# Graph convolution with residual layer norm: edge sums by a running pass of VectorE over 256 windows, in place of sum matmuls

**Profile.** The page is one execution under the profiler, slowest core; times in us unless marked ns, Lnnn a source line. Parts: engine busy times, 40 slices in busy tenths (PEclk is TensorE's granted clock), DMA queues, the critical chain, the costliest instruction groups (busy, mean ns, idle before and its releaser), DMA issues.

```text
span 3117.4 us, 59892 instructions
## 1 busy us (share of the span) xinstructions
PE 3072.6 (99%) x18198; PEld 3018.5 (97%) x18198; DVE 2201.3 (71%) x4678; ACT 1540.0 (49%) x2551; POOL 782.8 (25%) x791
## 2 busy tenths in 40 slices
PE   7799999999999999999999999999999999999998
PEld 2799999999999999999999999999999999999998
DVE  8667777777677777776777777767777776777775
ACT  8344444444444444444444444444444444444444
POOL 0322222222222222222222222222222222222221
PEclk9899999999999999999999999999999999999999
DMA  1244444444444444444444444444444444444442
GB/s 72 81 130 125 128 127 126 129 130 132 127 127 128 126 126 130 130 130 127 128 125 128 127 129 133 127 127 130 127 125 129 130 132 127 127 127 126 128 129 94
DMA packets 214254, 388.43 MB, mean 125 GB/s; under 512 B 100204, under 2 KB 100721, under 8 KB 214217
## 3 DMA queue, kind: packets, MB, share of 16 engines
q10 hardware_dynamic: 56256, 153.63, 18.9%
q1 hardware_dynamic: 114184, 157.40, 13.7%
q0 software_dynamic: 43792, 77.15, 9.4%
HBM read 311.10 MB, written 154.00 MB: 149 GB/s over the span
## 4 chain that ended last, share of the span: by engine, by line
PE 98%; DVE 1%; issue 0%; ACT 0%; DMA 0%; SPq 0%; DVEq 0%; POOL 0%; POOLq 0%; ACTq 0%
PE o_ps L790 53%; PE o_ps L796 26%; PE sum_ps L769 9%; PE z_ps L778 8%; PE z_ps L734 2%; DVE hot_hi L485 0%; DMA g_w<-source_weight,index 0%; DVE inverse L529 0%; ACT o_t L416 0%; DVE z_t L652 0%; ACT gh_t L394 0%; DMA window<-edge_list 0%; SPq L253 0%; ACT L373 0%; DVE y_t L668 0%
## 5 line engine op out<-in xcount | busy, mean ns | idle before, releaser
L790 PE MATMUL o_ps<-w_hi,zh_t 128*128 128x384 f32 x4692 | 1206.7, 338 | 0.0
L790 PE MATMUL o_ps<-w_lo,zh_t 128*128 128x384 f32 x4692 | 1204.2, 338 | 0.0
L400 ACT CAST zh_t<-z_ps 128x768 fp32r<-128x768 f32 x391 | 313.6, 802 | 1528.3 <-PE z_ps L778 1528.3
L659 DVE TENSOR_TENSOR zl_t<-z_ps,zh_t 128x768 fp32r<-128x768 f32 x391 | 374.4, 958 | 794.0 <-ACT zh_t L400 794.0
L312 POOL DMA_INDIRECT g_t<-in_x_dram,index x391 | 390.2, 998 | 2150.2 <-DVE gl_t L637 2067.7
L796 PE MATMUL o_ps<-w_hi,zl_t 128*128 128x384 f32 x4692 | 888.4, 338 | 0.0
L790 PEld LDWEIGHTS o_ps<-w_hi,zh_t 128*128 128x128 f32 x4692 | 857.2, 188 | 0.0
L790 PEld LDWEIGHTS o_ps<-w_lo,zh_t 128*128 128x128 f32 x4692 | 853.9, 188 | 0.0
L796 PEld LDWEIGHTS o_ps<-w_hi,zl_t 128*128 128x128 f32 x4692 | 829.7, 188 | 0.0
L316 POOL DMA_INDIRECT g_w<-source_weight,index x391 | 389.5, 996 | 132.3 <-issue 132.0
L416 ACT ACTIVATE o_t<-y_t,shift,rstd 128x768 f32<-128x768 f32 x391 | 398.7, 1020 | 8.1 <-DVE shift L688 8.1
(11 more groups left out here) (86 smaller groups left out, 944.7 us busy)
## 6 DMA issues: line engine op xcount, KB each, us to landing
x_t<-in_x_dram SPq DMA_DIRECT2D x390, 384.0 KB, 3.7
out_dram<-o_t ACTq DMA_DIRECT2D x390, 384.0 KB, 2.9
window<-edge_list SPq DMA_DIRECT2D x391, 1.0 KB, 2.5
g_t<-in_x_dram,index POOLq DMA_INDIRECT x391, 3.4
g_w<-source_weight,index POOLq DMA_INDIRECT x391, 2.9
w_raw<-in_W_dram SPq DMA_DIRECT2D x1, 2304.0 KB, 10.7
bias<-in_b_dram SPq DMA_DIRECT2D x1, 384.0 KB, 11.4
x_t<-in_x_dram SPq DMA_DIRECT2D x1, 240.0 KB, 3.6
```

Of the source, the lines that this page charges most:

```text
L659: dve.tensor_tensor(zl_t[:, k, :, :].rearrange("p c n -> p (c n)"), z_flat, zh_t[:, k, :, :].rearrange("p c n -> p (c n)").bitcast(F32), A ...
L790: nc.tensor.matmul(o_ps[k][:, h, 0:HALF], zh_t[:, k, c, :], part[:, c, h * HALF:(h + 1) * HALF], start=(c == 0 and part is w_hi), stop=False)
```

**Timings so far.**

| what | value |
|---|---|
| median of 3 runs | 3119.07 us (3117.46 to 3119.32) |
| profiled execution: its span | 3117.4 us, mean granted clock 0.994 |
| TensorE busy | 3072.6 us, 99% |
| VectorE busy | 2201.3 us, 71% |
| ScalarE busy | 1540.0 us |
| GpSimd busy | 782.8 us |
| four sum matmuls of a tile, share of the chain that ended last | 9% |
| transposes, share of that chain | 8% |
| product with W, share of that chain | 53% + 26% |
| DMA | 388.43 MB, mean 125 GB/s |

**Task.**

```python
# x (50000, 768), src and dst (25000,) sorted by dst, W (768, 768), b (768,)
loop = jnp.arange(n)
src, dst = concatenate([src, loop]), concatenate([dst, loop])
deg = segment_sum(ones_like(dst), dst, n)          # edges into a node, plus one
norm = rsqrt(deg)[src] * rsqrt(deg)[dst]
h = x @ W
out = segment_sum(h[src] * norm[:, None], dst, n) + b
x = layernorm(x + out)
```

**Patch.** Node n is now handled at partition n // 391 and tile n % 391, so that each partition holds 391 neighbouring nodes, and its edges are one contiguous stream, since they are sorted by destination. The stream of each partition is loaded once, 256 edges long. Window j is the j-th edge of every partition. For each window GpSimd gathers the rows and the weights, ScalarE scales them in place, and VectorE adds them to the running sum of the window before, or starts afresh where the destination changes (`scan`). The result is stored to DRAM (`window_sums`), and for each tile the last sum of each node is gathered from there (`gather_sums`). The window passes run nine ahead of the tiles and are over after 256. The sum matmuls and the split of the gathered rows are gone, z no longer reads PSUM, and the transposes have two PSUM buffers. z is now in units that make `inverse` the later factor. If a partition's sums come later than the windows allow, the general path is taken, as before for other conditions.

```diff
-    ROUNDS = (TILES - HEAD - 8) // UNROLL
+    LOOPS = ((7, 39), (247, 15), (347, 6))
+SCAN_AHEAD = 9
+GATHER_AHEAD = 12
+WINDOWS = 256
+    window_sums = nc.dram_tensor("window_sums", (WINDOWS * P, D), F32, kind="Internal").ap()
...
@@ sync
-                sp.dma_start(x_t[0:rows, t.slot(XR), :], x[bass.ds(t.n * P, rows), :]
+                sp.dma_start(x_t[0:rows, t.slot(XR), :], x[bass.ds(t.n, rows, TILES), :]
...
-            def load_window(t):
...
+            def store_sums(j):
+                sp.wait_ge(scan_ready, j.n + 1)
+                sp.dma_start(window_sums[bass.ds(j.n * P, P), :], a_t[:, j.slot(AR), :]
+                             ).then_inc(a_out[j.slot(AR)], 16)
...
+            def step(t):
+                if (t + SCAN_AHEAD).exists(WINDOWS):
+                    store_sums(t + SCAN_AHEAD)
+                if (t + 4 - XR).exists(TILES) and (t + 4).exists(TILES):
+                    load_x(t + 4)
...
@@ gpsimd
+            def gather_edges(j):
+                if j.off % 3 == 0:
+                    take_sources(j)
+                gather_rows(j)
+                gather_weights(j)
+
+            def gather_sums(t, taken):
+                at_least(pool, z_ready, (t - GR).n + 1)
...
+                j = t + LEAD - 1
+                if j.exists(WINDOWS):
+                    pool.wait_ge(a_out[j.slot(AR)], 16 * (j.round(AR) + 1))
...
+                rows = node_sums if taken else window_sums[0:windows_read(t) * P, :]
+                at = sum_ring[:, t.slot(6):t.slot(6) + 1]
                 pool.indirect_dma_start(out=g_t[:, t.slot(GR), :], out_offset=None, in_=rows,
...
+                def step(t):
+                    if (t + GATHER_AHEAD).exists(WINDOWS):
+                        gather_edges(t + GATHER_AHEAD)
+                    if (t + 3).exists(TILES):
+                        gather_sums(t + 3, taken)
...
@@ scalar
-            def gathered_high(t):
-                act.wait_ge(g_in[t.slot(GR)], 32 * (t.round(GR) + 1))
-                at_least(act, sum_ready, (t - 2).n + 1)
-                nc.scalar.activation(gh_t[:, t.slot(2), :], g_t[:, t.slot(GR), :], ACT.Copy,
-                                     scale=g_w[:, t.slot(GR):t.slot(GR) + 1]).then_inc(gh_ready, 1)
+            def scale_rows(j):
+                k = j.slot(HR)
+                act.wait_ge(h_in[k], 32 * (j.round(HR) + 1))
+                nc.scalar.activation(h_t[:, k, :], h_t[:, k, :], ACT.Copy, scale=h_w[:, k:k + 1]
+                                     ).then_inc(scaled_ready, 1)
...
-                act.dma_start(out[bass.ds(t.n * P, rows), :], o_t[0:rows, t.slot(OR), :]
+                act.dma_start(out[bass.ds(t.n, rows, TILES), :], o_t[0:rows, t.slot(OR), :]
...
@@ vector
-            def gathered_low(t):
...
-            def select(t):
...
+            def scan(j):
+                k = j.slot(AR)
+                dve.wait_ge(scaled_ready, j.n + 1)
+                at_least(dve, scan_ready, j.n)
+                at_least(dve, a_out[k], 16 * j.round(AR))
+                dve.scalar_tensor_tensor(out=a_t[:, k, :], in0=a_t[:, (j - 1).slot(AR), :],
+                                         scalar=keep[:, bass.ds(j.n, 1)], in1=h_t[:, j.slot(HR), :],
+                                         op0=ALU.mult, op1=ALU.add).then_inc(scan_ready, 1)
...
             def make_z(t):
                 dve.wait_ge(x_in[t.slot(XR)], 16 * (t.round(XR) + 1))
-                dve.wait_ge(sum_ready, t.n + 1)
+                dve.wait_ge(g_in[t.slot(GR)], 16 * (t.round(GR) + 1))
                 at_least(dve, zt_ready, (t - 2).n + 1)
-                dve.scalar_tensor_tensor(out=halves(z_t[:, t.slot(2), :]), in0=halves(x_t[:, t.slot(XR), :]),
-                                         scalar=dinv[:, bass.ds(t.n, 1)], in1=sum_ps[:, :, 0:HALF],
+                dve.scalar_tensor_tensor(out=z_t[:, t.slot(2), :], in0=g_t[:, t.slot(GR), :],
+                                         scalar=sum_scale[:, bass.ds(t.n, 1)], in1=x_t[:, t.slot(XR), :],
                                          op0=ALU.mult, op1=ALU.add).then_inc(z_ready, 1)
...
-                if (t + 2).exists(TILES):
-                    gathered_low(t + 2)
+                if (t + SCAN_AHEAD).exists(WINDOWS):
+                    scan(t + SCAN_AHEAD)
...
-                if (t + 2).exists(TILES):
-                    select(t + 2)
-                if t.off % 3 == 0 and (t + 6).exists(TILES):
-                    make_index(t + 6)
 
             dve.wait_ge(b_in, 16)
-            make_index(Tile(0, 0))
-            make_index(Tile(0, 3))
-            for k in range(2):
-                gathered_low(Tile(0, k))
-                select(Tile(0, k))
+            for k in range(SCAN_AHEAD):
+                scan(Tile(0, k))
             make_z(Tile(0, 0))
...
@@ tensor
-            def sum_rows(t):
-
-                k = t.slot(2)
-                pe.wait_ge(s_ready, t.n + 1)
-                pe.wait_ge(gl_ready, t.n + 1)
-                at_least(pe, z_ready, (t - 1).n + 1)
-                for part in (gh_t, gl_t):
-                    for h in range(2):
-                        ins = nc.tensor.matmul(sum_ps[:, h, 0:HALF], s_t[:, k, :], part[:, k, h * HALF:(h + 1) * HALF],
-                                               start=(part is gh_t), stop=(part is gl_t))
-                ins.then_inc(sum_ready, 1)
-
             def turn(t):
-
                 pe.wait_ge(z_ready, t.n + 1)
-                at_least(pe, zl_ready, (t - 1).n + 1)
+                at_least(pe, zl_ready, (t - 2).n + 1)
...
             def step(t):
                 if t.exists(TILES):
                     turn(t)
-                if (t + 1).exists(TILES):
-                    sum_rows(t + 1)
                 if (t - 1).exists(TILES):
                     multiply(t - 1)
```

More of the change, by code:

```diff
@@ L29, with __init__, last, below @@
 EPS = 1e-5
-S_LOW, S_FALL, S_STEP, S_SIGNED, S_INVERSE, S_DINV = 4, 8, 16, 17, 19, 25
-CONSTS = 11
+S_LOW, S_SIGNED, S_INVERSE, S_DINV = 5, 23, 25, 33
+CONSTS = 14
 C_TICKS = 6
 UNROLL = 6
-HEAD = 7
-FAR = 1 << 16
+LEAD = 7
+SCAN_AHEAD = 9
+GATHER_AHEAD = 12
+WINDOWS = 256
+FAR = 1 << 17
 class Tile:
-    def __init__(self, i, off):
-        self.i, self.off = i, off
+    def __init__(self, i, off, count=1, first=None):
+        self.i, self.off, self.count = i, off, count
+        self.first = off if first is None else first
     def __add__(self, d):
-        return Tile(self.i, self.off + d)
+        return Tile(self.i, self.off + d, self.count, self.first + d)
     def __sub__(self, d):
-        return Tile(self.i, self.off - d)
-    def exists(self, tiles):
-        return not isinstance(self.i, int) or 0 <= self.off < tiles
+        return self + -d
+    @property
+    def last(self):
+        return self.off + (self.count - 1) * UNROLL
+    def below(self, limit):
+        assert self.last < limit or self.off >= limit
+        return self.last < limit
+    def exists(self, limit):
+        assert self.off >= 0 or self.count == 1
+        return self.off >= 0 and self.below(limit)
     @property
@@ L127, in gnn_kernel @@
[L127 to L131, removed]
+        part_i = sb("part_i", [EP, EC], I32)
+        left = sb("left", [EP, EC], F32)
+        short = sb("short", [EP, EC], F32)
+        dst_tile = sb("dst_tile", [EP, EC], F32)
+        less_part = sb("less_part", [EP, EC], F32)
@@ new lines, in gnn_kernel @@
+        hot_tile = sb("hot_tile", [EP, HIST_UNROLL, TCOLS], BF16)
+        sign_part = sb("sign_part", [EP, HIST_UNROLL, P], BF16)
+        last_dst = sb("last_dst", [EP, 1], F32)
+        passed = sb("passed", [EP, P], F32)
+        chunk_at = sb("chunk_at", [P, 1], I32)
+        chunk_sb = sb("chunk_sb", [P, EC, 2], I32)
+        lower = sb("lower", [P, EC], F32)
+        lower_count = sb("lower_count", [P, 1], F32)
+        stream_at = sb("stream_at", [P, 1], I32)
+        stream = sb("stream", [P, WINDOWS, 2], I32)
@@ L145, in gnn_kernel @@
         dinv = sb("dinv", [P, TCOLS], F32)
[L146 to L152, removed]
-        general = sb("general", [1, 1], I32)
-        XR, WR, GR, YR, OR = 6, 6, 3, 3, 3
-        x_t = sb("x_t", [P, XR, D], F32)
[L157 to L161, removed]
+        running = sb("running", [P, TCOLS], F32)
+        excess = sb("excess", [P, TCOLS], F32)
+        most = sb("most", [P, 1], F32)
+        late = sb("late", [P, 1], F32)
+        sum_scale = sb("sum_scale", [P, TCOLS], F32)
+        missing = sb("missing", [P, TCOLS], F32)
+        sum_at = sb("sum_at", [P, TCOLS], F32)
+        sum_index = sb("sum_index", [P, TCOLS], I32)
+        general = sb("general", [1, 1], I32)
+        source_ring = sb("source_ring", [P, HR], I32)
+        sum_ring = sb("sum_ring", [P, 6], I32)
+        h_t = sb("h_t", [P, HR, D], F32)
+        h_w = sb("h_w", [P, HR], F32)
+        a_t = sb("a_t", [P, AR, D], F32)
+        x_t = sb("x_t", [P, XR, D], F32)
         g_t = sb("g_t", [P, GR, D], F32)
-        g_w = sb("g_w", [P, GR], F32)
```

(194 more changed lines are left out.)

272 lines of the change are left out of this document (122 added, 150 removed).

**Forecast.** The prediction took TensorE to set the pace, at a new period of about 6.96 us: 3119 less 285 for the sum matmuls plus 15 for the start makes 2849 us, given as 2850 us, from 2820 to 2925.

**Effect.** Slower: a run takes 26.8% more time than it did.

The kernel after the change took 3954.67 us (3954.1 to 3955.13, 4 runs), the kernel before 3118.77 us (3117.46 to 3119.32): a ratio of 1.2682, with a 95% interval of 1.2664 to 1.27. It is 836 us slower, where 269 us less were predicted.

What follows compares the result with a forecast made beforehand.

Steps and rivals of the forecast that it cites:

- The matmuls taken out: Four sum matmuls on TensorE's chain of waits, removed from all 391 tiles: 274 to 309 us saved, 285 us taken.
- VectorE and ScalarE stay below the new period: VectorE loses subtraction and selection, gains a pass per window in 256 tiles; ScalarE trades passes; both below about 6.96 us.
- Three indirect transfers per tile: GpSimd issues three instead of two per tile, at about 1 us busy each, which fits.
- A start that is 15 us longer: Before the first z pass, nine windows scaled and summed, the seventh stored, first tile's sums gathered: 15 us more.
- The DMA as the danger: First 256 tiles: 5.5 us DMA per 6.96 us tile; slower packets give 8.3 us tiles; 6% together with the general path.
- the sum 3119 - 285 + 15: Whole kernel: earlier time less the matmul saving plus the longer start, giving 2849 us.
- The worst case: DMA packets 1.5 times as long: 256 tiles of 8.3 us, 135 of 6.96 us, plus 125, so 3190 us.
- "slower": Whole kernel slower by over 0.2%: chance 0.06; DMA load and the general path were given 6% together.

**Why the prediction was wrong.**

The prediction said faster by 269 us, and the kernel was 836 us slower. The main cause is that the new layout ends in 48 tiles of 127 rows (50000 nodes in 128 partitions of 391 leave the last partition 48 short), and each load and each store of 127 rows went through a single DMA engine, the same one for both, at 25.8 GB/s together. Once loads and stores were both of that kind a tile took 30.3 us in place of 7, and for 26 of them VectorE waited for the load. With these transfers cut into 112 and 15 rows, and all else of the change left in, the kernel took 2868.2 us instead of 3954.67. With 127-row transfers put into the last tiles of the kernel before, it took 4174.81 us instead of 3119.

The loss can be summed, as an estimate. One engine has 48 loads and 48 stores to move, 48 x 30.3 = 1454 us. It starts when the first such load is issued, four tiles ahead, at tile 339 (2484 us), and 2484 + 1454 = 3938 us is near the end of the span of 3953 us. In that time the 52 tiles from 339 on would have taken 52 x 6.99 = 363 us, a difference of 1091 us. Measured were 3954.67 - 2868.2 = 1086 us.

**The matmuls taken out, 0.70 to 0.79 us in each of 391 tiles.** Right. The period went from 7.70 to 6.99 us, 0.71 us, and 391 times that is 278 us.

**VectorE and ScalarE stay below the new period of 6.96 us.** Right. From 600 to 1000 us VectorE was busy 287.29 and ScalarE 215.95 of 400 us, and TensorE all of it.

**Three indirect transfers per tile fit on GpSimd.** They fit, but not at the 1 us each that was assumed: over the whole kernel the gather of sums took 1.28 us, that of rows 1.24 us and that of weights 1.06 us on average. From 600 to 1000 us GpSimd was busy 212.06 of 400 us.

**A start that is 15 us longer, from the check of the general case to the first z pass.** The size of this piece was right, and another piece was left out. The first z pass came at 116.91 us instead of 94.42 us, 22.5 us later. Some 7 us of that lie before the check, which the prediction put at nothing: the matmuls that count the edges began at 14.86 us instead of 7.65 us, behind a longer preparation, and the flag of the general case was computed at 82.8 us instead of 75.9 us. From there to the first z pass it was 34.1 us instead of 18.5 us, 15.6 us more. The links that were named are on the chain of the kernel after (start us, length us):

```profile
101.51 6.38 DMA h_w<-source_weight,source_ring
107.92 0.94 ACT h_t L479
108.88 1.03 DVE a_t L718
109.93 2.27 DMA window_sums<-a_t
...
113.09 3.73 DMA g_t<-window_sums,sum_ring
116.91 1.03 DVE z_t L726
```

**The DMA as the danger: 79% of its time in the first 256 tiles, and, if packets took 1.5 times as long, 3190 us.** The share was forecast well: it was 0.76 at 248 GB/s. But packets did not take longer: 1 MB took 0.76 / 248, 3.1 us of the engines' time, against 0.43 / 130, 3.3 us, before. TensorE waited for nothing there, busy 400 of 400 us; only engines with time to spare waited, as GpSimd did for the stored sums. The danger that was named did not occur, and the one that did was in the tiles that were held to be safe.

**The step that failed** is the sum 3119 - 285 + 15, which takes the saving off all 391 tiles, the last 48 too. The worst case had the same assumption, with 135 tiles of 6.96 us behind the window passes. Each tile was given TensorE's period, and the DMA was costed as bytes over the rate of all 16 engines together. That rate, 1.0 MB in 7.69 us at a share of 0.43, was read from tiles of 128 rows, and it holds only for a transfer that is spread over the engines. The change takes the count of rows from 128 to 127 in 48 tiles, and the prediction did not ask what that does to the spread. The runs showed 1454 us of work for one engine (48 tiles of 30.3 us) in place of 363 us for TensorE. The rest of the sum held: 3119 less 278 us for the matmuls, plus 22.5 us for the start, is 2863 us, and the kernel with the cut transfers took 2868.2 us. The prediction gave "slower" a chance of 0.06 for other reasons, so that chance does not cover what happened.

The number of engines went with the count of rows. 127 rows held 1.02 engines. With 122 rows, 2 x 61, and the last five left out, the transfers held 2.0 engines and moved 50.9 GB/s. The Trainium skill, "DMA: Bandwidth & Descriptors", section "Why a DMA increments its semaphore by 16 and not by 1", says that a transfer runs on the largest number of engines up to 16 that divides the slowest dimension of both its sides, and gives 127 partitions as an example for one engine. Both counts agree with it. By the same section the 80 rows of the short tile that the kernel before has, 50000 - 390 x 128, would run on 16 engines. The profile page of the kernel before shows at least that one engine did not carry them: the load of that tile landed 3.6 us after its issue, where the full ones took 3.7 us, and 240 KB at 25.8 GB/s would be 9.5 us, an estimate.

```profile
x_t<-in_x_dram SPq DMA_DIRECT2D x390, 384.0 KB, 3.7
...
x_t<-in_x_dram SPq DMA_DIRECT2D x1, 240.0 KB, 3.6
```

Two readings of the traces could have misled. The issue of a 127-row load on SyncE's queue lasted 30.1 us, as though the issue itself were slow. With the stores alone cut, the same instruction lasted 16.2 us, so most of it was waiting behind the engine. And the granted clock was 0.65 in the tail, between the two levels of 1.2 and 2.4 GHz as an average of both. TensorE had stood idle for some 22 us before each tile. There the six transposes took 1.54 us in place of 0.81, and the 24 matmuls of a product 5.39 us in place of 4.47, some 1.6 us more together, against 26 us of waiting for the load. With the transfers cut the clock was 1.00 in these tiles, so the low clock went with the idling and was not the cause.

**What to carry to other kernels.**

When a change makes a tile ragged, look at the number of rows of its DMAs before their bytes: one row less than 128 took a tile from 7 to 30.3 us, while cutting each transfer into 112 rows, a multiple of 16, and 15 brought the pace of 7 us back. A DMA share is an average over 16 engines, and a share near 1/16 (here 0.08, with some gathers in it) while a consumer waits for a DMA points to a single engine at work. And a stall in one stage can hide a real gain in all the others, so compare the traces stage by stage before a change is given up: with the transfers cut, this change is 8% faster than the kernel before.

**What the runs showed of the hardware.**

- One DMA engine moved 25.8 GB/s with rows of 3072 bytes when loads and stores shared it, one packet of 121 ns after the other. With the stores cut into 112 and 15 rows, the 127-row loads moved 24.0 GB/s (12.00 MB in 500 us at a share of 5.9%).
- The load of x and the store of the result come from two different queues, and both used the same single engine: cutting only the stores took the tile from 30.3 to 16.5 us.
- Two transfers, of 112 and of 15 rows, on the same queue cost nothing that shows: with them the tail ran at TensorE's pace, busy 340 of 340 us.
- At 248 GB/s the DMA share was 0.76, and the gathers of rows landed in 5.9 us, where those of the kernel before took 3.4 us at 128 GB/s. That is longer, but with nine windows of lead no engine waited for it once the start was over.
